# Causal term of the maximum by 64-row products, and a new order of the steps

## The edit

The causal term is added by four products per step in place of two. Each has 64 contraction rows (`mask_q` and `mask_k`, in two halves of 64 keys), the two of a half on different row halves of TensorE and in different banks, and each covers half of the columns. GpSimd builds the two new operands by twelve selections in its `mod 0` step. The order of all steps is new; `load 5`, the first modulation weights, is now the second transfer. Of the schedule, only the beginning is shown.

```diff
-warm 0; stats1 0 0; fill 1 0; warm 1; load 0; load 4; silu; norm1 0 0; warm 2; mod 0; warm 3; stats1 0 1; mod_t 0;
-norm1 0 1; xn_t 0 0; fill 0 0; fill 1 1; load 8; warm 4; stats1 1 0; load 7; proj 0 1 0; warm 5; proj 0 0 0; xn_t 0 1;
-norm1 1 0; proj 0 0 1; load 5; xn_t 1 0; proj 0 1 1; fill 0 1; stats1 1 1; proj 1 0 0; warm 6; load 1-2; max 0 0;
-load 3; warm 7; load 6; norm1 1 1; load 11; load 10; max 0 1; stack 0 1 0; warm 8; max 0 2; proj 1 1 0; xn_t 1 1;
-mod 1; stack 0 0 0; max 0 3-5; values 0 1; max 0 6; load 9; max 0 7; values 0 0; max 1 0-1; stack 0 1 1; stack 0 0 1;
-max 1 2; warm 9-10; max_t 0; gate; max 1 3-5; stack 1 1 0; proj 1 0 1; max 1 6-7; score 0 0 0; values 1 0; max 1 8;
...
+load 0; load 5; load 4; stats1 0 0; load 1; warm 0; fill 1 0; warm 1; load 9; warm 2; norm1 0 0; silu; load 7; warm 3;
+stats1 0 1; load 3; mod 0; mod_t 0; load 2; fill 0 0; fill 1 1; load 8; load 11; stats1 1 0; load 6; norm1 0 1;
+xn_t 0 0; stack 0 1 0; warm 4; proj 0 1 0; norm1 1 0; stack 0 0 0; proj 0 0 0; warm 5; xn_t 0 1; proj 0 0 1; xn_t 1 0;
+stats1 1 1; proj 0 1 1; proj 1 0 0; warm 6; max 0 0-1; norm1 1 1; max 0 2; proj 1 1 0; warm 7; xn_t 1 1; mod 1;
+load 13; max 0 3-5; load 10; values 0 1; max 0 6-7; max 1 0; stack 0 1 1; max 1 1; values 0 0; max 1 2; stack 0 0 1;
+max_t 0; gate; gate_load; warm 8; max 1 3-5; proj 1 0 1; fill 0 1; max 1 6-7; score 0 0 0; warm 9; values 1 0;
+stack 1 0 0; max 1 8; score 0 0 1; max 1 9; warm 10-11; stack 1 1 0; score 0 0 2; warm 12; max 1 10; score 0 1 0;
+warm 13; score 0 1 1; mask 0 0; max 1 11; stack 1 0 1; pv 0 0 0; score 0 1 2; max 1 12-13; pv 0 0 1; max 1 14-15;
+values 1 1; max 2 0; load 12; max_t 1; mask 0 1; fold 0; max 2 1-2; pv 0 1 0; proj 1 1 1; max 2 3; score 1 0 0;
+max 2 4; pv 0 1 1; score 1 0 1; max 2 5; score 1 0 2; head_t 0 0; max 2 6; stack 1 1 1; score 1 0 3-4; head_t 0 1;
...
-        ident_b = sb("ident_b", [P, P], bf16)
-        mask_b = sb("mask_b", [P, P], bf16)
+        mask_q = sb("mask_q", [P, 2, P], bf16)
+        mask_k = sb("mask_k", [P, 2, HP], bf16)
...
                     for n in range(2 * b, s + 1):
                         for which in range(2):
                             pe.wait_ge(stack_loaded[n][which], STACK)
-                    pe.wait_ge(mask_ready, 1)
+                    pe.wait_ge(mask_step, 12)
                 free_bank(("max", s, u))
                 banks = PLAN[("max", s, u)][0]
                 n, qb = (u, 0) if j == 0 else (u // 2, 2 + u % 2)
@@ -455,14 +456,17 @@
                         rows = slice(ROWS * par, ROWS * (par + 1))
                         mm(ring[:, banks[par], at:at + w], Qs[b][rows, n, q * P:(q + 1) * P], Ks[b][rows, n, 0:w],
                            start=(at == 0), stop=False, skip_group_check=True)
-                for par in range(2):
-                    if j == 0:
-
-                        diagonal = ring[:, banks[par], :].rearrange("p (a k) -> p a k", a=2)[:, :, 0:P]
-                        masks = mask_b[:, :].unsqueeze(1).to_broadcast([P, 2, P])
-                    else:
-                        diagonal, masks = ring[:, banks[par], qb * P:(qb + 1) * P], mask_b[:, :]
-                    last = mm(diagonal, ident_b[:, :], masks, start=False, stop=True, skip_group_check=True)
+                for half in range(2):
+                    for par in range(2):
+                        rows = slice(ROWS * par, ROWS * (par + 1))
+                        if j == 0:
+                            blocks = ring[:, banks[par], :].rearrange("p (a k) -> p a k", a=2)
+                            diagonal = blocks[:, :, half * HP:(half + 1) * HP]
+                            masks = mask_k[rows, half, :].unsqueeze(1).to_broadcast([ROWS, 2, HP])
+                        else:
+                            diagonal = ring[:, banks[par], qb * P + half * HP:qb * P + (half + 1) * HP]
+                            masks = mask_k[rows, half, :]
+                        last = mm(diagonal, mask_q[rows, half, :], masks, start=False, stop=True, skip_group_check=True)
                 last.then_inc(filled, 1)
 
             def max_t(s):
                                  pattern=[[0, 1]], channel_multiplier=1).then_inc(zeros_ready if n < 3 else kpat_ready, 1)
             g_.memset(powers[:, :], -0.5)
             g_.memset(ident[:, :], 0.0)
-            g_.memset(ident_b[:, :], 0.0)
-            g_.memset(mask_b[:, :], 0.0).then_inc(zeros_ready, 1)
+            g_.memset(mask_q[:, :, :], 0.0)
+            g_.memset(mask_k[:, :, :], 0.0).then_inc(zeros_ready, 1)
             pool.wait_ge(zeros_ready, 5)
             g_.affine_select(out=ident[:, :], in_=ident[:, :], compare_op=ALU.not_equal, fill=1.0, base=0,
                              pattern=[[-1, P]], channel_multiplier=1).then_inc(ident_ready, 1)
-            g_.affine_select(out=ident_b[:, :], in_=ident_b[:, :], compare_op=ALU.not_equal, fill=1.0, base=0,
-                             pattern=[[-1, P]], channel_multiplier=1)
-            g_.affine_select(out=mask_b[:, :], in_=mask_b[:, :], compare_op=ALU.is_ge, fill=NEG, base=0,
-                             pattern=[[-1, P]], channel_multiplier=1).then_inc(mask_ready, 1)
+
+            def masks():
+
+                for a in range(2):
+                    rows, upper, lower = slice(HP * a, HP * (a + 1)), mask_k[HP * a:HP * (a + 1), :, :], mask_k[HP * a:HP * (a + 1), 1, :]
+                    g_.affine_select(out=upper, in_=upper, compare_op=ALU.is_ge, fill=NEG, base=0,
+                                     pattern=[[0, 2], [-1, HP]], channel_multiplier=1).then_inc(mask_step, 1)
+                    for half in range(2):
+                        part = mask_q[rows, half, :]
+                        g_.affine_select(out=part, in_=part, compare_op=ALU.not_equal, fill=1.0, base=-HP * half,
+                                         pattern=[[1, P]], channel_multiplier=-1).then_inc(mask_step, 1)
+                    pool.wait_ge(mask_step, 6 * a + 3)
+                    g_.affine_select(out=lower, in_=lower, compare_op=ALU.is_ge, fill=NEG, base=HP - 2,
+                                     pattern=[[0, HP]], channel_multiplier=-1).then_inc(mask_step, 1)
+                    for k in range(2):
+                        part = mask_q[rows, 1, HP * (1 - k):HP * (2 - k)]
+                        g_.affine_select(out=part, in_=part, compare_op=ALU.is_ge, fill=float(k), base=HP - 2,
+                                         pattern=[[0, HP]], channel_multiplier=-1).then_inc(mask_step, 1)
+                pool.wait_ge(mask_step, 12)
 
             def fill(which, b):
                 if which == 0 and b == 1:
@@ -884,7 +903,7 @@
 
             def mod(part):
                 if part == 0:
-
+                    masks()
                     for b in range(B):
                         last = g_.memset(Va[b][:, :, :, D:CT], 1.0)
                     last.then_inc(v_ones_ready, 1)
```

More of the change, by code:

```diff
@@ L24 @@
 QUARTER = P // 4
+HP = P // 2
 SCALE = 1.0 / D ** 0.5
@@ new lines @@
+stack 1 0 0; max 1 8; score 0 0 1; max 1 9; warm 10-11; stack 1 1 0; score 0 0 2; warm 12; max 1 10; score 0 1 0;
+warm 13; score 0 1 1; mask 0 0; max 1 11; stack 1 0 1; pv 0 0 0; score 0 1 2; max 1 12-13; pv 0 0 1; max 1 14-15;
+values 1 1; max 2 0; load 12; max_t 1; mask 0 1; fold 0; max 2 1-2; pv 0 1 0; proj 1 1 1; max 2 3; score 1 0 0;
+max 2 4; pv 0 1 1; score 1 0 1; max 2 5; score 1 0 2; head_t 0 0; max 2 6; stack 1 1 1; score 1 0 3-4; head_t 0 1;
+max 2 7; mask 1 0; score 1 0 5; max 3 0; attn_t 0; score 1 0 6; max 3 1; score 1 1 0; max_t 2; max 3 2-3; mask 1 1;
@@ new lines @@
+score 1 1 1; pv 1 0 0; score 1 1 2; max 3 4-5; pv 1 0 1; max 3 6; score 1 1 3; max 3 7; score 1 1 4; max 3 8-10;
+score 1 1 5; out_proj 0; score 1 1 6; max 3 11; mod_t 1; score 2 0 0; stats2 0; max 3 12; mask 2 0; pv 1 1 0;
+max 3 13; score 2 0 1; mask 2 1; score 2 0 2; norm2 0; pv 1 1 1; score 2 1 0; max 3 14; pv 2 0 0; head_t 1 0;
+score 2 1 1-2; max 3 15; head_t 1 1; fold 1; pv 2 0 1; max_t 3; mix 0; xn2_t 0; attn_t 1; pv 2 1 0-1; out_proj 1;
+score 3 0 0; mask 3 0; score 3 0 1; head_t 2 0; key 0; score 3 0 2; head_t 2 1; score 3 0 3; stats2 1; attn_t 2;
@@ L74 @@
+square 0; score 3 0 4-6; out_proj 2; score 3 1 0-2; pv 3 0 0-1; stats2 2; score 3 1 3; mask 3 1; norm2 1-2;
+score 3 1 4-5; rec 0; score 3 1 6; xn2_t 1; value 0; pv 3 1 0; mix 1; finish 0; pv 3 1 1; xn2_t 2; head_t 3 0-1;
+rec 1; square 1; attn_t 3; mix 2; key 1; out_proj 3; stats2 3; norm2 3; square 2; finish 1; key 2; value 1; rec 2;
+xn2_t 3; mix 3; value 2; key 3; rec 3; square 3; value 3; finish 2-3
 """
@@ L209, in adaln_attention_channel_mix_kernel @@
         LATE = 16 * 4
-        zeros_ready, ident_ready, mask_ready = sem("zeros_ready"), sem("ident_ready"), sem("mask_ready")
+        zeros_ready, ident_ready, mask_step = sem("zeros_ready"), sem("ident_ready"), sem("mask_step")
         kpat_ready, k_filled, q_filled, v_ones_ready = (sem("kpat_ready"), sem("k_filled"),
```

## What the kernel has to compute

```python
mod = (silu(c) @ wmod).reshape(16, 6, 1, 256)      # sa, ca, ga, sb, cb, gb
ga, gb = sign(ga) * max(|ga|, 0.25), sign(gb) * max(|gb|, 0.25)   # a sign of 1 at 0
h = layernorm(x) * (1 + ca) + sa
q, k, v = split(h @ in_proj.T)                      # 16 heads x 16
s = where(causal, q @ k.T / 4, -inf)
x = x + ga * (softmax(s) @ v) @ out_proj.T
h = layernorm(x) * (1 + cb) + sb
hp = h shifted by one token (zeros first)
r = sigmoid((mu_r * h + (1 - mu_r) * hp) @ W_r.T)
k = relu((mu_k * h + (1 - mu_k) * hp) @ W_k.T) ** 2
out = x + gb * r * (k @ W_v.T)                      # x: 16 x 512 x 256, f32
```

## Where the time went without the edit

| | us |
|---|---|
| device time, median of 3 (lowest to highest) | 158.6 (157.79 to 159.08) |
| profiled execution: its own time | 158.47 |
| its span on the slowest core | 156.7 |
| TensorE products, busy (1176 instructions) | 137.2 (88%) |
| VectorE, busy | 103.7 (66%) |
| ScalarE, busy | 75.6 (48%) |
| GpSimd, busy | 48.3 (31%) |
| chain of waits: TensorE, VectorE, ScalarE, DMA | 69%, 11%, 6%, 5% |

### One profiled run, no edit

How to read it: one execution, slowest core, us unless ns; L and a number is a source line. 1 busy time by engine, 2 the same in 40 slices (tenths; PEclk the granted TensorE clock), 3 DMA queues, 4 the chain that set the end, 5 groups by cost and what they waited for, 6 DMA issues and landing times.

```text
span 156.7 us, 2991 instructions; the slowest of 8 cores (154.8 to 156.7 us)
## 1 busy us (share of the span) xinstructions
PE 137.2 (88%) x1176; PEld 93.9 (60%) x1176; DVE 103.7 (66%) x177; ACT 75.6 (48%) x99; POOL 48.3 (31%) x70
## 2 busy tenths in 40 slices
PE   3028978999999999999999999998999999996990
PEld 0014756676656556567655566666776777884770
DVE  1606895886698769657885969857646155387813
ACT  7504834231112664238963565594798954404130
POOL 5601073100033352005000914539415620035220
PEclk9999999999999999999999999999999999999997
DMA  4898268470000877045003000000000000001111
GB/s 81 225 370 180 81 239 228 164 244 2 0 0 14 304 183 252 0 79 201 0 6 75 2 0 4 0 0 8 4 0 4 0 0 4 0 2 67 67 67 67
DMA packets 9581, 12.64 MB, mean 81 GB/s; under 512 B 856, under 2 KB 7136, under 8 KB 9440
## 3 DMA queue, kind: packets, MB, share of 16 engines
q1 hardware_dynamic: 9568, 12.46, 26.2%
HBM read 4.98 MB, written 1.05 MB: 39 GB/s over the span
## 4 chain that ended last, share of the span: by engine, by line
PE 69%; DVE 11%; ACT 6%; DMA 5%; issue 4%; POOL 2%; SPq 1%; POOLq 0%; DVEq 0%
PE ring L535 13%; PE pv_bank L510 11%; PE ring L456 10%; PE ring L431 9%; PE ring L490 8%; PE ring L465 7%; DMA mod_sb<-mod_w 5%; DVE post_area L822 4%; ACT PT L631 4%; PE ring L559 4%; DVE norm_area L709 3%; PE ring L519 2%; PE pv_bank L379 2%; DVE rmax L769 1%; PE ring L420 1%
## 5 line engine op out<-in xcount | busy, mean ns | idle before, releaser
L631 ACT ACTIVATE PT<-ring 128x1024 f32<-128x1024 f32 x40 | 39.6, 1028 | 16.6 <-PE ring L490 16.4
L769 DVE TENSOR_REDUCE rmax<-ring 128x2 f32<-128x768 f32 (+1 forms) x32 | 33.7, 1086 | 8.2 <-PE ring L465 8.0
L913 POOL TENSOR_SCALAR_AFFINE_SELECT PT<-PT 128x512 f32<-128x512 f32 (+1 forms) x24 | 19.0, 802 | 29.4 <-ACT PT L631 29.2
L456 PE MATMUL ring<-Ks,Qs 64*128 64x256 f32 (+3 forms) x128 | 22.1, 383 | 0.6 <-ACT PT L631 0.4
L510 PE MATMUL pv_bank<-PT,Va 128*32 128x256 f32 (+1 forms) x384 | 20.0, 347 | 0.0
L490 PE MATMUL ring<-Qs,Ks 64*128 64x256 f32 (+1 forms) x192 | 18.5, 305 | 0.3 <-DVE rmax L769 0.3
L431 PE MATMUL ring<-hT,qk_sb 128*128 128x256 f32 x64 | 16.9, 414 | 1.8 <-ACT hT L597 1.8
L761 DVE TENSOR_REDUCE rmax<-ring 128x6 f32<-128x768 f32 x16 | 14.8, 953 | 4.1 <-PE ring L465 4.1
L490 PEld LDWEIGHTS ring<-Qs,Ks 64*128 64x128 f32 x192 | 13.1, 185 | 5.7 <-issue 2.9
L456 PEld LDWEIGHTS ring<-Ks,Qs 64*128 64x128 f32 x128 | 10.8, 184 | 8.3 <-issue 4.5
L431 PEld LDWEIGHTS ring<-hT,qk_sb 128*128 128x128 f32 x64 | 12.8, 208 | 4.7 <-ACT hT L597 2.8
(11 more groups left out here) (80 smaller groups left out, 180.3 us busy)
## 6 DMA issues: line engine op xcount, KB each, us to landing
Ks<-post_area SPq DMA_DIRECT2D x12, 256.0 KB, 2.7
Qs<-post_area SPq DMA_DIRECT2D x12, 256.0 KB, 2.9
xin<-x SPq DMA_DIRECT2D x4, 256.0 KB, 8.5
gated_w<-mod_w SPq DMA_DIRECT2D x1, 1024.0 KB, 11.4
late_sb<-late_w SPq DMA_DIRECT2D x4, 256.0 KB, 7.7
out<-post_area SPq DMA_DIRECT2D x4, 256.0 KB, 2.0
mod_sb<-mod_w SPq DMA_DIRECT2D x1, 512.0 KB, 8.2
gate_sb<-gate_rows SPq DMA_DIRECT2D x2, 256.0 KB, 5.1
```

The costliest lines, as they stand in the source:

```text
L456: mm(ring[:, banks[par], at:at + w], Qs[b][rows, n, q * P:(q + 1) * P], Ks[b][rows, n, 0:w], start=(at == 0), stop=False, skip_group_check ...
L631: fn(PT[:, k % PT_PAIRS, :, :], pair(("score", s, o, v)), ACT.Exp, scale=SCALE).then_inc(taken["act"], 1)
L769: v.tensor_reduce(out=rmax[:, s, qh, n:H:PAIRS], in_=banks[:, :, 0:(qh + 3) * P], axis=AX.X, op=ALU.max)\
L913: g_.affine_select(out=part, in_=part, compare_op=ALU.is_ge, fill=0.0, base=0, pattern=[[0, 2], [0, heads], [1, P]], channel_multiplier=-1 ...
```

## Forecast, written ahead of the run

TensorE was taken to bound the kernel from about 15 to 130 us, as long as VectorE keeps up. From 158.6 us, 3 us for the start and 4.5 us for the causal term gave 151.1 us; range 147 to 155.5 us.

## Measured

The edit saved 5.7% of the run time.

The new kernel takes 149.5 us (median of 4 runs, 148.89 to 149.77) against 158.6 us for the kernel before beside it (median of 3): a ratio of 0.943, 95% interval 0.937 to 0.949, so 9.1 us or 5.7% faster. A fourth run of the kernel before took 175.43 us, in a slower state that some executions fall into, and isn't counted. The profiled execution has spans of 144.8 to 147.8 us on the eight cores, where the kernel before has 154.8 to 156.7 us.

What follows compares the result with a forecast made beforehand.

Steps and rivals of the forecast that it cites:

- the start: Before the first projection: modulation weights issued second land near 6 us, key weights gate at 11 to 12 us; 3 us saved.
- the causal term: In the maximum steps: four 64-row products over half the columns save up to 10 us, part absorbed by VectorE; 4.5 us taken.
- What bounds the kernel: TensorE, about 15 to 130 us: work removed comes off the end nearly one for one, as long as VectorE keeps up.
- half the columns: In the maximum steps: halved streamed columns save 0.05 us in each of 32 steps and 0.11 us in 16, 3.4 us.
- the idle before the weight loads: Before the 128-row products, 6.9 us over 32 steps: if changing between 64 and 128 rows causes it, some goes.
- Twice as many weight loads and instructions: In the maximum steps: a cost of the four products set against the savings, given no size.
- The rest of the new order: The schedule apart from the earlier modulation weights: counted as nothing.
- The tail: After 130 us: keeps its dependences and about its length.
- The selections on GpSimd: Twelve new selections, about 0.25 us each, end long before the first maximum at 29 us.
- The way to the slow side: Key weights land past 15 us, four causal loads cost more than halved columns return, new order adds stalls: 160 us.

## Looking back

### Why the prediction came out right, and which of its steps did not

The prediction was 151 us, between 147 and 155.5 us, and the kernel takes 149.5 us. The direction holds, and so does the mechanism of the largest term, though the prediction offered it only as an "if". Three terms of the sum were mis-sized, and that the time came within 1.5 us is partly luck: the start was put 1.4 us too high, the causal term 2.25 us and the order 1.1 us too low.

**What bounds the kernel.** It said that TensorE's time from 15 to 130 us comes off the end nearly one for one as long as VectorE keeps up. That holds, with a share lost: with the new products alone, in the old order, TensorE's 48 maximum steps took 6.5 us less and 5.25 us of it reached the end; with the new order it was 8.0 and 6.75 us. The rest went into waits: in the old order TensorE's idle time from 30 to 90 us grew from 0.70 to 3.02 us, and VectorE's share of the chain from 11% to 20%.

**The causal term, forecast 4.5 us.** This is the main cause of the measured outcome: 6.75 us of the 9.1 us, as the difference between the new order with the old and with the new products, measured from the first maximum step to the end (123.97 and 117.22 us). The forecast counted up to 10 us on TensorE and let VectorE absorb more than half; TensorE gained 8.0 us and only 1.25 us were absorbed. Of its two parts, the first, half the columns, it took as certain and put at 3.4 us; it measured 1.6 us with terms of 64 rows and 2.8 us with terms of 128 rows. The second, the idle before the weight loads, it offered only as an "if", with "some of the 6.9 us". That was the larger: with all columns kept and only the rows changed from 128 to 64, the rest of the kernel fell from 123.97 to 118.79 us, 5.2 us, and the device time from 155.6 to 150.5 us. The idle time before the term's loads, summed over 48 steps, is 8.95 us with 128 rows, whether over all columns or half, and 4.5 us with 64 rows. A second part the prediction didn't see: behind the term of 128 rows the load of a 64-row product came 0.21 us after the term's, and behind a term of 64 rows, over the same columns, after 0.08 us. Before a product of 128 rows it is the other way round, 0.07 and 0.22 us. So the change of TensorE between products of 64 and of 128 rows, in either direction, was what the step mostly paid for. The new order has 128 such changes with the old term and 68 with the new one; counting also the changes to and from products that use only 32 columns (their load comes 0.21 us after that of a term of 128 rows, and behind them the next load sits idle for 0.20 us, whether it has 64 or 128 rows), it is 148 and 81. The 67 fewer are worth 5.2 us at the end with all columns and 3.95 us with half: 0.06 to 0.08 us each. The Trainium skill, "TensorEngine Tiling (Array Packing)", section "Key Properties", states it: "Changing tiling mode (not just tile) drains the TensorE". By that rule the cost hangs on the change and not on the columns; the trace agrees, with 0.21 to 0.22 us where the height changes and 0.07 to 0.08 us where it stays.

**Twice as many weight loads and instructions.** It set these against the gain, without a size. They cost nothing that shows: four loads of 64 rows take 0.11 us, as two of 128 rows did.

**The start, forecast 3 us.** It gave 1.6 us (mean start of the first maximum step 28.1 to 26.5 us). The modulation weights were to land near 6 us; they landed at about 7.4 us, and on the slowest core their product starts only at 8.26 us, after the small inputs, which were pushed back by a place and release the ScalarE step at 7.50 us. The key weights were to gate the first projection at 11 to 12 us. They are the ninth transfer, six places later than before and not five, landed at 13.19 us on the slowest core and gated the projection at 13.33 us. Over the eight cores the first projection starts at 12.7 us on average, against 13.9 us, and six of the eight wait there for the key weights. The first sixteen projection products take 6.0 us on average, against 5.8 us before, where sixteen later ones take 3.5 us; the granted clock reads 1.00 in these stretches in both, so the records don't show why. The load order itself is a small matter: with the first modulation weights fifth again the first maximum starts 1.0 us later (150.2 us), and with the key weights fourth nothing is gained (149.5 us), because the second quarter of the input then lands later and VectorE works in its fixed order.

**The rest of the new order, counted as nothing.** This step failed. The order is worth 1.1 us after the first maximum with the old products and 2.6 us with the new ones (119.85 to 117.22 us). The traces put it in three places (medians of the eight cores). In the tail, from the last evacuation of the attention output on, it is 0.8 us, and between the last maximum step and that evacuation 0.7 us (28.2 to 27.5 us), both with either kind of product. In the stretch of the maximum steps the new order costs 0.35 us with the old products (73.27 to 73.62 us) and gives 1.16 us with the new ones (68.03 to 66.87 us). Two things differ there. TensorE's idle time in the stretch falls by 0.64 us with the old products and by 1.07 us with the new ones. And the new order puts the old products into 12 more changes of height or width (136 to 148), the new ones into as many as before (81 and 81); at 0.09 us each (6.0 us of TensorE for the 67 changes above) that is an estimated 1.1 us, most of the 1.5 us between the two.

The tail is the one place where the cause shows in the rows. The prediction expected it to keep its length: from the start of the last evacuation of the attention output to the start of VectorE's last instruction it takes 22.96 us in the old order and 22.16 us in the new one, with either kind of product. In the kernel before, a GpSimd addition (L943) runs when VectorE's subtraction (L282) starts:

```profile
144.39 1.27 POOL L943 TENSOR_TENSOR post_area<-post_area,xin 128x512 f32<-128x512 f32 x1 [1.75 <-DVE post_area L835]
144.69 1.51 DVE L282 TENSOR_TENSOR post_area<-h 128x512 f32<-128x512 f32 x1 [0.39 <-ACT h L663]
```

After, the same addition is nearly done when the subtraction starts, and that takes 0.69 us:

```profile
135.45 1.27 POOL L962 TENSOR_TENSOR post_area<-post_area,xin 128x512 f32<-128x512 f32 x1 [2.12 <-DVE post_area L839]
...
136.61 0.69 DVE L283 TENSOR_TENSOR post_area<-h 128x512 f32<-128x512 f32 x1 [1.25 <-ACT h L667]
```

That is 0.8 us, all of the tail's gain. For the 0.7 us ahead of it, and for the idle time among the maximum steps, no single step was isolated.

**The selections on GpSimd** were to end long before the first maximum. They run from 10.4 to 13.6 us on the slowest core, and with the new products alone the first maximum starts as early as before (28.1 us on average), so they cost nothing.

**The way to the slow side** (key weights past 15 us, four loads dearer than two) did not come about: they landed at 13.2 us, and the loads were free.

### What to carry to other kernels

Small products of full height between products of half height cost more than their columns: look for idle time before a weight load that nothing in the profile is the cause of, and give the small product the height of its neighbours, even with more instructions and, if need be, with zeros. Count the neighbours before sizing the gain, since a step followed by a full-height product only moves the change and gets little (about 0.1 us here, against about 0.25 to 0.3 us with a half-height product behind it). An order of steps is good only for the products that it was made for, so work it out anew when they change, and count the changes of height in it: here the same new order was worth 1.1 us with the old products, which it put into more changes, and 2.6 us with the new ones.

### What the runs showed of the hardware

- Four bf16 weight loads of 64 rows, two on each row half, take 0.11 to 0.12 us together, as long as two of 128 rows. In the trace the loads of a pair on the two row halves start 0.003 us apart and run side by side.
- A change between products of 64 and of 128 rows, in either direction, costs TensorE about 0.09 us (6.0 us over 67 changes): the idle time before the term's load is 0.09 us longer in each step with 128 rows (for instance 0.19 us against 0.10 us), whether the term has all columns or half, and the next product's load follows the term's by 0.21 to 0.22 us in place of 0.07 to 0.08 us. The same 0.21 us stand between two products of 128 rows when the second uses 32 columns. At the end each change that went was worth 0.06 to 0.08 us.
- VectorE slows beside GpSimd. The normalizations of 256 elements (L709) took 1.6 us each beside GpSimd's memsets (two in 3.19 us from 21.87 us on) and 0.37 us each without them, and the subtraction above 1.51 us in place of 0.69 us. The kernel before, VectorE and GpSimd at that place:

```profile
21.15 3.77 POOL L882 MEMSET Qs<- 128x1024 f32 x4
...
21.87 3.19 DVE L709 TENSOR_SCALAR norm_area<-xin,mv,rs 128x256 f32<-128x256 f32 x2
```

The new kernel puts these memsets later, and its normalization runs free:

```profile
15.99 0.73 DVE L713 TENSOR_SCALAR norm_area<-xin,mv,rs 128x256 f32<-128x256 f32 x2
```

The Trainium skill, "SBUF — State Buffer", section "Who interferes with whom", states that a VectorE instruction with two inputs in SBUF contends with a GpSimd instruction that reads SBUF, as its second input comes through an interface that the two share. The trace agrees for the subtraction, which has two inputs: it starts 0.30 us after the addition and takes 0.82 us longer than alone. Had it stood still until the addition's end at 145.66 us and then taken its 0.69 us, it would have ended at 146.35 us (an estimate); it ended at 146.20 us, so it was held for most of the overlap and not quite all.
